# Thirty-two attention steps as one straight program instead of a loop of four turns

### What is the reference?

```python
for l in range(DEPTH):                          # DEPTH = 2
    # inside attn_block, 16 heads of 64, 32 memory keys ahead of the 256 of the sequence:
    dots = jnp.einsum('bhid,bhjd->bhij', q, k) * SCALE
    dots = jnp.einsum('bhij,hk->bkij', dots, pre)
    dots = jnp.where(causal[None, None], neg, dots)
    vk = jax.lax.top_k(dots, TOPK)[0][..., -1:]
    dots = jnp.where(dots < vk, neg, dots)
    attn = jax.nn.softmax(dots, axis=-1)
    attn = jnp.einsum('bhij,hk->bkij', attn, post)
    out = jnp.einsum('bhij,bhjd->bhid', attn, v)
    x = attn_block(layer_norm(x, ...), ...) + x
    x = ff_block(layer_norm(x, ...), ...) + x
```

### Which lines change?

`STEPS` becomes 32 in place of 8, the loop around the body goes, and `slot`, which gives the place of a sequence in `x`, no longer holds the loop's register but is a constant.

```diff
-STEPS = 2 * PAIR
+STEPS = B // 2 * PAIR
...
-        with nc.Fori(0, B * PAIR // (2 * STEPS)) as turn:
-            def slot(s):
-
-                return turn * (2 * STEPS // PAIR) + (2 * (s // PAIR) + {0: 0, 3: 1}[s % PAIR])
-
-            run([(s, step_jobs) for s in range(STEPS)], order, TILES * STEPS, slot, lambda s: slot(s) + 2)
+        def slot(s):
+
+            return 2 * (s // PAIR) + {0: 0, 3: 1}[s % PAIR]
+
+        run([(s, step_jobs) for s in range(STEPS)], order, TILES * STEPS, slot, lambda s: slot(s) + 2)
```

### What does the profiler show before the change?

The page is one execution under the profiler, slowest core; times in us unless marked ns, Lnnn a source line. Parts: engine busy times, 40 slices in busy tenths (PEclk is TensorE's granted clock), DMA queues, the critical chain, the costliest instruction groups (busy, mean ns, idle before and its releaser), DMA issues. The chain is left out here.

```text
span 4956.0 us, 88313 instructions
## 1 busy us (share of the span) xinstructions
PE 3852.0 (78%) x22038; PEld 2750.9 (56%) x22038; DVE 4123.4 (83%) x24352; ACT 2073.8 (42%) x6762; POOL 1070.1 (22%) x2760
## 2 busy tenths in 40 slices
PE   4787778777777777787777777777778758898688
PEld 3555555555555555455555555555555537765477
DVE  4999999989999999899999998999999832365522
ACT  2444444434444444444444443444444313322133
POOL 1222222212222222222222222222222121011110
PEclk8777777777777778777777886877777759877699
DMA  2111111111111111111111111111111010000000
GB/s 77 25 26 26 26 24 24 24 23 25 24 24 24 25 27 23 24 26 24 26 24 26 25 18 29 25 25 24 26 25 24 14 37 1 1 1 1 1 1 18
DMA packets 176839, 110.41 MB, mean 22 GB/s; under 512 B 74946, under 2 KB 173380, under 8 KB 176324
## 3 DMA queue, kind: packets, MB, share of 16 engines
q1 hardware_dynamic: 176324, 104.64, 11.9%
HBM read 16.52 MB, written 2.10 MB: 4 GB/s over the span
## 5 line engine op out<-in xcount | busy, mean ns | idle before, releaser
L701 DVE MATCH_REPLACE8 left<-top,left 128x112 f32<-128x112 f32 (+16 forms) x4064 | 1026.5, 263 | 0.0
L715 DVE MAX8 top<-left 128x8 f32<-128x104 f32 (+17 forms) x3808 | 870.6, 272 | 3.5
L555 PE MATMUL bank<-spost,e 128*128 128x128 f32 (+15 forms) x2816 | 601.4, 352 | 336.7 <-POOL spost L796 336.7
L796 POOL TENSOR_SCALAR spost<-post,rtotal 128x128 f32<-128x128 f32 x1024 | 430.3, 430 | 1717.3 <-DVE rtotal L644 1248.1
L548 PE MATMUL bank<-gathered,pre 128*128 128x288 f32 (+30 forms) x2048 | 586.4, 408 | 217.1 <-DMA gathered<-dots 183.7
L555 PEld LDWEIGHTS bank<-spost,e 128*128 128x128 f32 (+15 forms) x2816 | 427.2, 209 | 507.3 <-POOL spost L796 392.6
L548 PEld LDWEIGHTS bank<-gathered,pre 128*128 128x128 f32 x2048 | 407.4, 237 | 369.8 <-DMA gathered<-dots 249.6
L715 DVE MAX8 top<-left_again 128x8 f32<-128x92 f32 (+27 forms) x1792 | 535.0, 349 | 0.0
L604 ACT COPY mixed<-bank 128x136 f32<-128x136 f32 (+19 forms) x640 | 202.4, 337 | 778.8 <-PE bank L548 435.3
L625 ACT COPY pT<-bank 128x128 f32<-128x128 f32 (+11 forms) x1536 | 327.2, 263 | 267.3 <-PE bank L555 259.9
L701 DVE MATCH_REPLACE8 left_again<-top,left_again 128x92 f32<-128x92 f32 (+13 forms) x1344 | 413.3, 324 | 0.0
(11 more groups left out here) (206 smaller groups left out, 6932.8 us busy)
## 6 DMA issues: line engine op xcount, KB each, us to landing
gathered<-dots SPq DMA_DIRECT2D x32, 144.0 KB
gathered<-dots SPq DMA_DIRECT2D x32, 140.0 KB
gathered<-dots SPq DMA_DIRECT2D x32, 136.0 KB
v<-in_mem_v SPq DMA_DIRECT2D x33, 128.0 KB, 2.2
gathered<-dots SPq DMA_DIRECT2D x32, 132.0 KB
gathered<-dots SPq DMA_DIRECT2D x32, 128.0 KB
ew<-in_ew SPq DMA_DIRECT2D x16, 256.0 KB, 5.3
gathered<-dots SPq DMA_DIRECT2D x32, 124.0 KB
```

The costliest lines, as they stand in the source:

```text
L555: last = nc.tensor.matmul(post_bank[n % 2][base(k):base(k) + m, k * P:(k + 1) * P], powers(n)[:, j:j + m], spost[:, n % 2, :], start=True, ...
L701: at[n] = link(dve.match_replace(to, top[:, n % TOPS, r - 8:r], remaining(n, r - 8), TAKEN))
L715: at[n] = link(dve.max(top[:, n % TOPS, r:r + 8], remaining(n, r)))
L796: pool.tensor_scalar(spost[:, n % 2, :], post[:, now[n // TILES], :], column(rtotal, n), 1.0, ALU.mult, ALU.mult).then_inc(s_spost, 1)
```

### How long did it take before?

| what | value |
|---|---|
| time, median of 3 runs | 4967.74 us (4960.43 to 4977.77) |
| the profiled execution's own time | 4957.73 us |
| its span in the trace | 4956.0 us |
| VectorE (DVE) busy | 4123.4 us, 83% |
| TensorE (PE) busy | 3852.0 us, 78% |
| ScalarE (ACT) busy | 2073.8 us, 42% |
| GpSimd (POOL) busy | 1070.1 us, 22% |
| instructions in the trace | 88313 |
| granted TensorE clock, mean | 0.789 |

### What happened to the run time?

Run time went down by 1.4%.

The straight program took 4894.91 us (median of 6 runs, 4886.60 to 4905.75) against 4963.32 us (6 runs, 4955.52 to 4977.77): a ratio of 0.9861, 95% interval 0.9842 to 0.9879, so 68.4 us less. The profiled execution took 4892.40 us, with a span of 4890.7 us and a mean granted clock of 0.797 (0.789 before).

A forecast was written before the change was run, and what follows sets the result against it. The prediction took VectorE to set the pace: 50.4 us of idling at three restarts less 2.6 us of ordinary idling saves 47.8 us, taking 4967.7 to 4920 us, with 4903 to 4942 at 8 chances in 10.

The forecast's parts named there:

- VectorE sets the pace on both sides of the border: In whole steps of the second turn VectorE is busy 591.99 of 610 us, so all saved time counts.
- the next step's tiles are mixed ahead: At the three former restarts, the next step's first 16 tiles are mixed during the end of the step before.
- no VectorE work is added: Across the kernel, writing the loop out neither adds nor drops VectorE work.
- the saving of 47.8 us: At three restarts, 50.4 us of VectorE idling in 30 us windows falls to 2.6 us.
- the ordinary idle share: In the 90 us around the three restarts, VectorE should then idle at 2.9%, which is 2.6 us.
- the other steps: Steps outside the three 30 us windows around the restarts: the forecast counted no saving there.
- first passages through new code: In the three later turns, instructions now run once each; this might return about 3 x 10.5 = 31 us, giving about 4951.
- straight code that can't be fed: In 24 later steps, stalls of 2.7 us each return 65 us, about 4985; slower by over 0.3% had chance 0.03.

The follow-up runs named there:

- the three experiments on the first chip: The kernel before with its loop written as four drained programs, 4935.64 us; with turns of 4 steps, 5031.84; the straight program with tiles unmixed at three borders, 4924.56.
- the three on the second: The kernel before with one turn of 32 steps, 4892.14 us; with semaphores cleared twice as four straight programs, 4946.21, and in the loop, 4969.28.
- the longer clear: Semaphores of the tile programs cleared twice, here in the kernel before written as four straight programs of 8 steps: 4946.21 us.

### Why was the prediction right in direction and wrong in size?

The main cause of the gain is that three of four restarts of an empty pipeline are gone. Before, the first step of each later turn took 138.8 to 141.8 us; the same steps take 118.9 to 119.4 now, and with the last steps of the turns set against them (2.6 us shorter before, as they had no next step to mix for) a restart cost 19.0 us, three of them 57.0 of the 68.8 us that the 32 steps became shorter. With the loop kept but holding all 32 steps in one turn the kernel took 4892.1 us, as the straight program's 4894.9 did. So it is the turns that cost, and not the loop's form.

That VectorE sets the pace on both sides of the border, that the next step's tiles are mixed ahead once there is a next step in the program, and that no VectorE work is added all held: VectorE was busy 4123.4 us and is busy 4119.2, and at the border it now works 29.24 of 30 us. When the tiles were not mixed ahead at the three borders, in one program without clearing or barrier, 29.7 us came back. When the four programs of 8 steps were drained and cleared, but written without a loop, 40.7 came back. The unmixed tiles are thus the larger part of a restart; counted by steps in the traces it is 12.5 us per border without clearing or barrier, 16.9 with them and 19.0 with the loop.

The term that failed is the saving of 47.8 us, 15.9 per restart: the sum took a restart to be over within a window of 30 us and set the ordinary idle share after it. The steps show 57.0, 19.0 per restart. VectorE is held up once more, some 65 us after a restart, in the middle of the step. Busy time before by window: length, TensorE, its weight loads, VectorE, ScalarE, GpSimd, granted clock, DMA share, GB/s. The first restart began at 1037.60 us, the second at 2004.60:

```profile
1060.00:1070.00 10.00, 8.83 (x54) 5.60 (x56) 9.61 (x67) 2.22 (x9) 2.03 (x7) 0.50 0.20 40
1070.00:1080.00 10.00, 9.83 (x63) 6.04 (x62) 9.70 (x79) 2.12 (x7) 1.50 (x4) 0.50 0.01 2
1080.00:1090.00 10.00, 8.99 (x35) 7.86 (x35) 9.58 (x66) 3.30 (x11) 2.49 (x8) 0.50 0.02 3
...
1100.00:1110.00 10.00, 10.00 (x70) 7.25 (x68) 5.66 (x33) 5.46 (x17) 4.08 (x12) 0.92 0.27 38
...
2040.00:2050.00 10.00, 7.16 (x56) 5.58 (x54) 9.70 (x71) 3.23 (x11) 1.95 (x6) 1.00 0.07 9
...
2060.00:2070.00 10.00, 10.00 (x46) 8.14 (x46) 9.29 (x60) 6.30 (x16) 2.28 (x7) 0.79 0.17 27
```

After the drain TensorE's granted clock was at its lower level (0.50, 1.2 GHz, from 2014.93 to 2021.40 us in the second restart, after TensorE had worked 3.23 of the 10.33 us before). After the first restart it was still there up to 1090 us, with TensorE busy nearly throughout, and at 1100 to 1110 VectorE worked only 5.66 of 10 us while TensorE worked all 10. The whole first step was granted 0.71 to 0.74 on the mean against 0.79 to 0.81 in the same places now. VectorE's waits in the kernel before, 1100 to 1112 us:

```profile
DVE e L724 <- ACT e L609: 2.6, 1, 2.6
DVE z L751 <- PE bank L499: 1.5, 1, 1.5
```

With a wait of 0.2 us behind them they come to 4.3 us, and so do the waits in the same place after the third restart. After the second, where the clock was back at 1.00 from 2040 to 2050 us, they are 0.7 us. That restart cost 16.5 us by its steps, near the 15.9 forecast; the first and third cost 19.4 and 21.2. These waits stood outside the window that was summed. That the lower clock made them is argued from this comparison; no run held the clock up through a restart. Clearing and the barrier are not needed for it: in the one program whose tiles were not mixed ahead the clock was 0.50 from 1993.51 to 2023.18 us, with TensorE busy 25.4 of 29.7 us, and VectorE then worked 6.84 of the 10 us from 2033.18.

The Trainium skill's page "TensorE: Matmul & The Clock Gate", in its Part 1, says that the array's clock falls to half when it has been idle and comes back with activity, and that the same kernel can differ from run to run in how long it stays low. The trace agrees with the fall, with the 0.50 after the drain. With the return it agrees less readily: after the first restart the clock stayed at 0.50 over 30 us in which TensorE was busy 27.7. The runs bear out that they differ: 17 of the kernel before on one chip had mean granted clocks of 0.782 to 0.788 and took 4976.4 to 4954.9 us.

The second part of the miss is the other steps, which the forecast left as they were. Ordinary steps of the same VectorE work go with the granted clock: in the kernel before those with 730 or 731 VectorE instructions took 116.1 to 116.7 us at 0.81, 118.8 to 119.7 at 0.77 and 121.0 at 0.76. In one of the last kind ScalarE waited 11.8 us for TensorE's mixing in the last 31 us, and VectorE 3.6 us for ScalarE. In the two traces the 26 steps away from the borders gave 11.8 us. One trace of each does not fix that size: the same 26 steps took 3087.1 us in the straight program and 3078.6 in the loop of one turn, though the two kernels take the same time. The rest of the 25 us between 4920 and 4894.9 is small: the kernel before had a median of 4967.7 us when the forecast was made and of 4963.3 in the later six runs (4.4), the traced pair lies 65.3 us apart and the medians 68.4 (3.1), and the stages around the steps took 3.5 us back.

Written as four drained programs without a loop the kernel took 4935.6 us, 27.9 less than with the loop. Only 5 us of these are seen at the restarts, three of them shorter by 1.7 us on the mean. Lengthening the drained programs' restarts past the loop's left them at 4946.2, still 21.8 us below the loop. So the loop of four turns brings some 20 us that the wait at the restart doesn't show. They do not look like a price per turn: when the loop turned eight times over 4 steps each, four more restarts cost 17.1 us each, the turn included, against 13.6 for a restart without the loop, which leaves about 3.5 us per turn and not the 9 of 27.9 / 3. They go with a granted clock lower by 0.007 to 0.008 on the mean; what lowers it stays open, and the 41 and 28 us are differences between kernels rather than two causes that were each isolated.

The Trainium skill's "Advanced Engine Details and Errata", under Control Flow Timing, prices a branch at about 51 ns and a compare-and-branch at about 108 ns. An estimate from that page for three turns is below 0.5 us; the measured 27.9 us, and the 5 us seen directly, are far more, so the branches' own time does not account for it.

The risk that was named, first passages through new code giving 31 us back, did not come. What had looked like it, 38.1 us of VectorE's idling in the first turn against 27.2 in the second, lies mostly in ordinary steps: the six behind the first step took 716.8 us in the first turn, where four of them were granted 0.77, and 709.8 in the second. In the straight program the same six, which run once there, take 707.2. Most of the rest is in the first step of all, which starts from an empty pipeline too: it took 128.07 us with 118.76 of VectorE work before, and takes 128.36 with 118.72 now. The way to a slower kernel, straight code that can't be fed, is ruled out by steps of 115.9 to 116.2 us all along the straight program, as short as any of the loop.

### What carries over to other kernels?

Price a restart by whole steps, the first step after it and the last before it against ordinary ones, and not by the hole in the leading engine alone: here the hole gave 47.8 us and the steps 57.0. When a software pipeline works ahead inside a program, let the program be as long as it can, or let the work ahead cross the loop's end, which no run here tried; taking the loop itself away is not needed. And before a few tenths of a per cent are explained, look at how far the same kernel moves with its granted clock.

### What did the runs show of the hardware that was not expected?

The time of one and the same kernel follows TensorE's mean granted clock though VectorE leads: the kernel before took 4974.7 and 4976.4 us at 0.782, 4954.9 and 4957.2 at 0.788, on one chip.

The records of VectorE's short instructions differ without the pace differing. A MATCH_VALUE_LOAD had a mean of 82 ns before and 74 after, which reads like a gain of the change over 4064 of them. But the three experiments on the first chip had 82 or 83 ns and the three on the second 75, with and without a loop, and a step granted 0.81 took 116.05 us on the one and 116.07 on the other. The four straight programs on the first chip, then those with the longer clear on the second (line, operation, count, busy us, mean ns, idle before):

```profile
L701 DVE MATCH_VALUE_LOAD left<-top,left 128x8 f32 x4064 | 336.7, 83 | 4.4
```

```profile
L701 DVE MATCH_VALUE_LOAD left<-top,left 128x8 f32 x4064 | 306.4, 75 | 4.4
```

A shorter mean in a row is no saved time until the steps show it.
